# Row sums of the last attention unit: pairs of tiles instead of a chain of six

## The diff under test

In the last unit of the last group, the segment of six tiles becomes three segments of two, each with its own multiplication by ones into `s_ps`. The tables made from `SEG` (which adds there are, when sums and values are multiplied, which buffer holds a tile) follow from it. All other units keep their segments.

```diff
-    def segments(j):
+    def segments(g, j):
         full, last = list(range(j * TT)), list(range(j * TT, (j + 1) * TT))
         pairs = [full[k:k + 2] for k in range(0, len(full), 2)]
+        if (g, j) == (NG - 1, NB - 1):
+            return pairs + [last[:2], last[2:]]
         return pairs[:-1] + [pairs[-1] + last] if pairs else [last]
 
-    SEG = [... for g in range(NG) for j in range(NB) for seg in segments(j)]
+    SEG = [... for g in range(NG) for j in range(NB) for seg in segments(g, j)]
```

More of the change, by code:

```diff
@@ L577, in unit_ended @@
         return g * NB + j if kt == STEPS[j] - 1 else None
-    def segments(j):
+    def segments(g, j):
         full, last = list(range(j * TT)), list(range(j * TT, (j + 1) * TT))
         pairs = [full[k:k + 2] for k in range(0, len(full), 2)]
+        if (g, j) == (NG - 1, NB - 1):
+            return pairs + [last[:2], last[2:]]
         return pairs[:-1] + [pairs[-1] + last] if pairs else [last]
-    SEG = [[(g * NSTEP + S0[j] + kt) for kt in seg] for g in range(NG) for j in range(NB) for seg in segments(j)]
+    SEG = [[(g * NSTEP + S0[j] + kt) for kt in seg] for g in range(NG) for j in range(NB) for seg in segments(g, j)]
     SEG_OF = {x: s for s, seg in enumerate(SEG) for x in seg}
```

## The computation

```python
xn = _layernorm(x)
scores = einsum('bhqd,bhkd->bhqk', q, k)          # q, k, v are products of xn
scores = where(causal, scores, -inf)
attn = softmax(scores / sqrt(32), axis=-1)        # exp / sum over keys
ctx = einsum('bhqk,bhkd->bhqd', attn, v)
x + (einsum('bsa,oa->bso', ctx, W_o) + b_o) + ffn(xn)
```

## The kernel as it stood

| what | us |
|---|---|
| time, median of 3 runs (lowest, highest) | 3501.94 (3498.49, 3505.9) |
| time of the profiled execution | 3499.65 |
| span of the profiled execution | 3497.9 |
| TensorE busy in the span | 3388.9 (97%) |
| GpSimd busy in the span | 1951.6 (56%) |
| GpSimd's adds of tiles (432, line 763), busy | 1556.3 |

### One profiled run, no edit

How to read it: one execution, slowest core, us unless ns; L and a number is a source line. 1 busy time by engine, 2 the same in 40 slices (tenths; PEclk the granted TensorE clock), 3 DMA queues, 4 the chain that set the end, 5 groups by cost and what they waited for, 6 DMA issues and landing times. The chain is left out here.

```text
span 3497.9 us, 51040 instructions
## 1 busy us (share of the span) xinstructions
PE 3388.9 (97%) x18640; PEld 2103.8 (60%) x18640; DVE 2294.2 (66%) x4925; ACT 1734.1 (50%) x3363; POOL 1951.6 (56%) x709
## 2 busy tenths in 40 slices
PE   7999999999999799999999999999999999999698
PEld 6887887887887345554555555554554555554287
DVE  6554555455555687787787787787787787786122
ACT  4333333333333156666666666666666666666412
POOL 1212121211121377777787787777787787777644
PEclk9999999999999699999999999999999999999899
DMA  5343234323423723313313313313313313300277
GB/s 160 108 133 96 85 115 131 93 86 119 130 88 91 145 58 73 74 49 73 81 42 73 83 40 73 83 40 73 83 40 73 83 40 73 83 22 7 82 259 258
DMA packets 219740, 314.50 MB, mean 90 GB/s; under 512 B 17633, under 2 KB 84193, under 8 KB 219489
## 3 DMA queue, kind: packets, MB, share of 16 engines
q1 hardware_dynamic: 211040, 294.46, 31.6%
q10 hardware_dynamic: 8448, 16.78, 1.3%
HBM read 176.43 MB, written 134.22 MB: 89 GB/s over the span
## 5 line engine op out<-in xcount | busy, mean ns | idle before, releaser
L763 POOL TENSOR_TENSOR probs<-probs 128x2048 f32<-128x2048 f32 (+3 forms) x432 | 1556.3, 3604 | 503.1 <-ACT probs L784 478.3
L784 ACT ACTIVATE probs<-scores_t 128x512 f32<-128x512 f32 (+3 forms) x2560 | 1229.1, 535 | 863.1 <-PE scores_t L905 451.1
L838 DVE TENSOR_REDUCE m_part<-scores 128x1 f32<-128x512 f32 x1536 | 953.8, 681 | 220.6 <-PE scores L891 217.0
L891 PE MATMUL scores<-k_stack,q_stack 96*128 96x512 f32 (+2 forms) x2560 | 1037.9, 410 | 39.2 <-DMA v_group<-v_all 18.1
L905 PE MATMUL scores_t<-q_stack,k_stack 97*128 97x512 f32 (+2 forms) x2560 | 1002.6, 397 | 10.6 <-ACT probs L784 5.4
L905 PEld LDWEIGHTS scores_t<-q_stack,k_stack 97*128 97x128 f32 x2560 | 486.9, 191 | 509.9 <-ACT probs L784 239.8
L843 DVE CUSTOM_DVE_ANT_0 junk<-scores,tri 128x128 f32<-128x128 f32 (+3 forms) x1024 | 460.8, 487 | 213.8 <-PE scores L891 198.6
L919 PE MATMUL o_ps<-probs,v_group 128*32 128x512 f32 (+3 forms) x5120 | 579.4, 541 | 0.4 <-ACT probs L784 0.4
L891 PEld LDWEIGHTS scores<-k_stack,q_stack 96*128 96x128 f32 x2560 | 503.0, 197 | 116.4 <-DVE m_part L838 28.1
L210 POOL TENSOR_TENSOR x_block<-x_block,bias 128x512 f32<-128x512 f32 x68 | 137.5, 2052 | 627.1 <-DVE xn L328 627.1
L464 PE MATMUL ring<-a_hi,w_hi 128*128 128x512 f32 x768 | 304.8, 397 | 6.8 <-DVE f_out L438 3.0
(11 more groups left out here) (86 smaller groups left out, 3285.5 us busy)
## 6 DMA issues: line engine op xcount, KB each, us to landing
q_stack<-q_hi SPq DMA_DIRECT2D x128, 256.0 KB, 4.5
k_stack<-k_hi SPq DMA_DIRECT2D x128, 256.0 KB, 5.8
x_block<-in_x SPq DMA_DIRECT2D x17, 1024.0 KB, 6.5
q_hi<-st_hi SPq DMA_DIRECT2D x64, 256.0 KB, 2.6
q_lo<-st_lo SPq DMA_DIRECT2D x64, 256.0 KB, 3.3
k_hi<-st_hi SPq DMA_DIRECT2D x64, 256.0 KB, 3.5
k_lo<-st_lo SPq DMA_DIRECT2D x64, 256.0 KB, 4.2
v_all<-v_st SPq DMA_DIRECT2D x64, 256.0 KB, 2.3
```

The source lines that it names most:

```text
L763: nc.gpsimd.tensor_tensor(acc[:, :, col:], acc[:, :, col:], tile[:, :, col:], ALU.add)\
L784: nc.scalar.activation(pr[BUF[x]][:, h, col:], sT[(x * HG + h) % NS][:, col:], ACT.Exp, scale=SCALE).then_inc(ex_done, 1)
L838: nc.vector.tensor_reduce(dst, mx[s][:], AX_X, ALU.max).then_inc(mx_freed, 1)
L891: nc.tensor.matmul(dst[:, 0:w], qs[(g * NB + j) % NQ][0:QK_ROWS, h, r * P:(r + 1) * P], ks[g % 2][0:QK_ROWS, h, c * BLK:c * BLK + w], star ...
```

## Timing with the edit

The edit hardly moved the run time (-0.21%).

| | before | after |
|---|---|---|
| time, median of 20 runs taken in turns, us | 3499.84 | 3492.85 |
| lowest, highest, us | 3496.49, 3506.07 | 3488.37, 3497.6 |
| ratio (95% interval) | | 0.9979 (0.9973 to 0.9985) |
| span of the profiled execution, us | 3497.9 | 3491.4 |

The kernel became faster by 7.0 us: 0.20% by the two medians, 0.21% by the ratio in the table, whose interval is 5.2 to 9.4 us.

A forecast was written before the change was run, and what follows sets the result against it. GpSimd's chain of adds was taken to set the end of attention. Sparing 7.46 us there, limited by exponentials some 1.1 us later, with a narrower last sum, moves ScalarE's copy from 3294.75 to 3288.9: 5.8 us less, 3496.1 us, range 3491.5 to 3500.5.

The forecast's parts named there:

- GpSimd is spared 7.46 us by two adds fewer: Last unit's GpSimd adds: five taking 16.71 us become three of 4.57, 3.42 and 1.26, 9.25 us in all.
- Not all of that is gained, as the last add waits for the last exponential: End of attention: last add cannot start before the last exponential, forecast at 3286.7; last add done at 3288.05.
- The sum of pair 10-11 and the earlier product of tile 13 with the values, both now ahead of the last scores, make the exponentials 1.1 us late: TensorE ahead of the last scores: added work delays scores and exponentials some 1.1 us, last exponential at 3286.7.
- The last sum becomes about 0.5 us, as it is narrower: TensorE's last sum: 256 columns instead of 512, about 0.5 us against 1.93, judged by 0.42 us for 128 columns.
- The strongest way against it, adds stalling the new groups on TensorE: TensorE groups before scores wait for GpSimd's adds, stalling exponentials several microseconds each; saving paid back, time 3503 us.
- The time, 5.8 us less and most likely within 0.2%: Whole kernel: 3496.1 us against 3501.94; chances 0.33 faster by over 0.2%, 0.63 within, 0.04 slower by over 0.2%.

## Review

### Why the prediction was right, and what it left out

The main cause, shown: in the last unit two adds of tiles left GpSimd's queue, and the end of attention waited for that queue. With adds of the same size put back and all else as changed, the copy of the sums came 17.44 us after the add of tile 11, where it came after 18.76 us before and 12.74 us with the change: 4.70 of the 6.02 us were gone again. That run's time was 3498.0 us, 0.9993 of before (0.9983 to 1.0003), where the change has 0.9979 (0.9973 to 0.9985); as these intervals still overlap, the time points the same way and the timeline shows it.

- *GpSimd is spared 7.46 us by two adds fewer.* Right: 16.71 us for the five less 9.30 for the three that are left (4.56, 3.46, 1.28) is 7.41. The two adds themselves are 6.96 of it (4.58 and 2.38, the means of such adds in the kernel before). The rest fits the chain, in which each add waits for the one before: with two adds of the same sizes put back that do not wait for it, the five took 16.24 us.
- *Not all of that is gained, as the last add waits for the last exponential.* Right, and this makes the size: the last add was done 4.73 us sooner (11.98 after 16.71), and the rest went into 1.53 and 1.14 us in which GpSimd waits for exponentials. With only tile 12 no longer added, the last add was done 3.24 us sooner, with only tile 14 no longer added 2.66; that is 5.90 in sum, where both together gave 4.73.
- *The sum of pair 10-11 and the earlier product of tile 13 with the values, both now ahead of the last scores, make the exponentials 1.1 us late.* Right in size: 1.03 us, 10.62 after 9.59. The runs put it down to the sum alone. With only tile 12 no longer added, this sum stands there and tile 13 is multiplied with the values no earlier: 10.62. With only tile 14 no longer added, tile 13 comes earlier but the sum does not: 9.70. The prediction left out that tile 11, too, is multiplied with the values a step earlier; that made the last exponentials of tile 12 start 0.86 us late, but the last ones of tile 13 only 0.05.
- *The last sum becomes about 0.5 us, as it is narrower.* Nearly right, and in part by luck: it took 0.64 us, and from the last add's end to the copy 2.05 us became 0.76. The prediction went by the columns alone and took its price from a 128-column row whose granted clock was 1.00, where the last sum before had 0.50; it gave no reason why the clock would be high. With the two adds of the same size put back, the 256 columns took 1.08 us after TensorE had waited, at 0.50. With 27 products of no use ahead of the last sum of the kernel before, the 512 columns took 1.06 instead of 1.93, at 1.00. So width and clock each have a part: of 1.93 to 0.64 us, 0.85 by the width at the lower clock, the other 0.44 by the clock, which is 2.4 GHz in the change, where TensorE's work goes on up to the last sum. The Trainium skill, "TensorE: Matmul & The Clock Gate", Part 1, calls the throttled clock the default that activity releases; the trace agrees, with 0.50 granted after 6.70 us without products and 1.00 when it was kept busy.
- *The strongest way against it, adds stalling the new groups on TensorE.* It did not come: the sum of pair 10-11 followed the products of tile 13 directly (3282.87 behind 3282.20), and the add it needs was done by 3280.68.
- *The time, 5.8 us less and most likely within 0.2%.* The copy came 5.89 us sooner by the traces' own times and 6.02 us counted from the add, so the sum of terms held. The measured median is 7.0 us lower, which is on the line of 0.2% (0.20% by the medians, 0.21% by the ratio): the measurement cannot say which side it is. The time itself, 3496.1 us, was 3.3 us above the measured 3492.85: 2.1 of that are the kernel before, whose median is 3499.84 over 20 runs where the prediction subtracted from the 3501.94 of 3, and 1.2 the gain. The interval of 5.2 to 9.4 us holds 5.8 and 6.02, and what no part of the change touches varies more than the difference: from the copy to the end of the span the seven traces, one of each kernel here, have 202.03 to 205.34 us (203.15 before, 202.54 with the change). Whether the other 1 us is more than scatter stays open; no run here can tell.

On the price of such an add: the Trainium skill, "GPSIMD Engine Reference", section 3.1, gives 4497 ns for an add of 2048 fp32 elements on GpSimd; the mean of the 240 in the kernel before is 4583 ns, 2% more, so the trace agrees.

### What to carry to other kernels

At the end of a stage, where nothing follows to hide it, look for the engine whose queue drains last. Work taken from it gains only until another input of its last piece is what it waits for, so do not count the busy time saved: here 6.96 us of adds moved the last add by 4.73 us. Whatever the waiting engine does next also has its price: TensorE's sum of 512 columns cost 1.93 us after a wait of 6.70 us, 1.94 after one of 2.42, and 1.06 where the engine was kept busy. To compare two traces for a change of 0.2%, count from an event just ahead of the change, since the same code reached that event up to 8.6 us apart.

### What was not expected of the hardware

An add on GpSimd whose two inputs are the same buffer, written in place, took 3.61 us for 2048 elements a partition and 1.90 for 1024, against 4.56 and 2.36 with a second buffer as input, in a kernel that otherwise differs only in two waits behind these adds: a fifth less. These are one add of each size in each kernel, and why it is so is not shown. A stand-in for an operation must read what the operation reads.
